# Expert down products of a fused attention and expert layer: full fp32 or three fp32r products of high and low parts

**Trace summary.** The page is one execution under the profiler, slowest core; times in us unless marked ns, Lnnn a source line. Parts: engine busy times, 40 slices in busy tenths (PEclk is TensorE's granted clock), DMA queues, the critical chain, the costliest instruction groups (busy, mean ns, idle before and its releaser), DMA issues.

```text
span 82.3 us, 1766 instructions; the slowest of 8 cores (81.5 to 82.3 us)
## 1 busy us (share of the span) xinstructions
PE 76.9 (93%) x651; PEld 61.1 (74%) x651; DVE 50.2 (61%) x125; ACT 50.1 (61%) x105; POOL 42.8 (52%) x46
## 2 busy tenths in 40 slices
PE   3999999999999999998999999999999999999900
PEld 1333577888658998896897897698969798989700
DVE  0088632849988759749848749575856491462060
ACT  4100389955356979599499399679797592132110
POOL 3038379999509945961941603991489025070000
PEclk9999999999999999999999999999999999999999
DMA  1978999999999999999610000000000000000001
GB/s 15 296 153 258 340 288 324 307 344 350 329 322 335 304 350 343 342 297 333 251 56 0 0 0 0 0 8 0 0 0 0 8 0 0 8 0 0 0 0 64
DMA packets 4439, 12.40 MB, mean 151 GB/s; under 512 B 496, under 2 KB 976, under 8 KB 4432
## 3 DMA queue, kind: packets, MB, share of 16 engines
q1 hardware_dynamic: 4288, 12.16, 45.9%
q10 hardware_dynamic: 144, 0.15, 0.6%
HBM read 12.17 MB, written 0.13 MB: 149 GB/s over the span
## 4 chain that ended last, share of the span: by engine, by line
PE 87%; DVE 5%; ACT 2%; issue 2%; POOL 1%; POOLq 0%
PE ps L526 14%; PE ps L480 12%; PE ps L429 10%; PE ps L334 8%; PE ps L336 7%; PE ps L335 7%; PE ps L446 6%; PE ps L471 3%; PE ps L494 3%; PE ps L456 3%; PE ps L380 2%; PE ps L390 2%; PE ps L384 2%; PE ps L344 2%; DVE probs L731 2%
## 5 line engine op out<-in xcount | busy, mean ns | idle before, releaser
L876 POOL TENSOR_TENSOR up_lo<-up_w,up_hi 128x704 fp32r<-128x704 f32 x16 | 26.9, 1705 | 20.9 <-ACT up_hi L633 20.9
L718 DVE TENSOR_REDUCE negmax<-ps 128x1 f32<-128x1024 f32 (+3 forms) x12 | 12.0, 1041 | 3.0 <-PE ps L434 3.0
L526 PE MATMUL ps<-zeros 128*128 128x512 bf16 x38 | 11.7, 470 | 1.3 <-POOL zeros L828 1.3
L633 ACT ACTIVATE up_hi<-up_w 128x704 fp32r<-128x704 f32 x16 | 12.4, 796 | 0.0
L480 PE MATMUL ps<-down_w,hid_t 128*128 128x256 f32 (+1 forms) x50 | 12.3, 379 | 0.0
L334 PE MATMUL ps<-up_hi,xo_hi 128*128 128x352 f32 x32 | 11.0, 345 | 0.0
L336 PE MATMUL ps<-up_hi,xo_lo 128*128 128x352 f32 x32 | 10.3, 322 | 0.0
L335 PE MATMUL ps<-up_lo,xo_hi 128*128 128x352 f32 x32 | 10.3, 321 | 0.0
L526 PEld LDWEIGHTS ps<-zeros 128*128 128x128 bf16 x38 | 4.3, 118 | 7.3 <-issue 4.1
L480 PEld LDWEIGHTS ps<-down_w,hid_t 128*128 128x128 f32 (+1 forms) x50 | 8.9, 190 | 0.9
L613 ACT ACTIVATE th<-ps 128x352 f32<-128x352 f32 (+1 forms) x10 | 4.3, 433 | 4.9 <-PE ps L336 3.0
(11 more groups left out here) (123 smaller groups left out, 149.9 us busy)
## 6 DMA issues: line engine op xcount, KB each, us to landing
up_w<-w SPq DMA_DIRECT2D x8, 704.0 KB, 14.5
down_w<-w SPq DMA_DIRECT2D x6, 384.0 KB, 15.0
probs<-xk SPq DMA_DIRECT2D x3, 256.0 KB, 5.5
down_w<-w SPq DMA_DIRECT2D x3, 256.0 KB, 11.6
up_w<-w SPq DMA_DIRECT2D x2, 352.0 KB, 8.3
x<-xk SPq DMA_DIRECT2D x1, 256.0 KB, 3.3
wraw<-wk SPq DMA_DIRECT2D x1, 256.0 KB, 6.9
wraw<-wq SPq DMA_DIRECT2D x1, 256.0 KB, 7.0
```

The source lines that it names most:

```text
L526: nc.tensor.matmul(bank(B_UP + 1), zeros[:, 0:P], zeros[:, :], start=True, stop=True)
L633: nc.scalar.activation(up_hi[:, u % 2, e], up_w[:, u % SLOTS, e], ACT.Copy).then_inc(s_uphi, 1)
L718: nc.vector.tensor_reduce(negmax[:, c, n[0]:n[-1] + 1], scored(s, c), axis=X, op=ALU.max, negate=True).then_inc(s_max, 1)
L876: pool.tensor_tensor(out=up_lo[:, u % 2, e], in0=up_w[:, u % SLOTS, e], in1=up_hi[:, u % 2, e].bitcast(F32), op=ALU.subtract).then_inc(s_u ...
```

**Old kernel.**

| What | Value |
|---|---|
| median of 3 runs | 84.86 us (84.52 to 85.2) |
| the profiled execution's own time | 84.55 us |
| its span | 82.3 us, slowest of 8 cores (81.5 to 82.3) |
| TensorE (PE) busy | 76.9 us, 93% |
| VectorE (DVE) busy | 50.2 us, 61% |
| ScalarE (ACT) busy | 50.1 us, 61% |
| GpSimd (POOL) busy | 42.8 us, 52% |
| chain that ended last | PE 87%, DVE 5%, ACT 2%, issue 2%, POOL 1% |
| down products (line 480) in that chain | 12% |
| zero products (line 526) in that chain | 14% |
| ACT busy between 15 and 65 us, by stretches of 5 us | 38.7 of 50 us |
| last instruction of PE ends, output's store is issued | 78.37 us, 80.19 us |

**Computes.**

```python
def reference(x, ...):                      # x: 1 x 1024 x 256
    xn = layernorm(x)
    s = attention(xn)                       # 8 heads, two causal softmaxes of 16 dims each: o1 - lam * o2,
                                            # RMS-normed by head, scaled, @ Wo
    g = silu(ffn(xn))
    return x + s * g

def ffn(x):                                 # T x 256, 16 experts of 176 hidden columns, 4 of them per token
    cw = routing_weights(sigmoid(x @ gate_w.T))                # T x 16, zero for experts not chosen
    h = silu(einsum('td,edh->teh', x, w1)) * einsum('td,edh->teh', x, w3)
    y = einsum('teh,ehd,te->td', h, w2, cw)
    z = silu(x @ sw1) * (x @ sw3) @ sw2     # the shared expert, 352 hidden columns
    return y + z
```

**Modification.** Down products are computed from high and low fp32r parts, as the up products are: `split_down` on ScalarE rounds the down weights' high part and on GpSimd subtracts for the low part; the transposed hidden values are rounded to `hid_hi` by ScalarE, and VectorE subtracts for `hid_lo` (`hidden_low`); TensorE then makes three products per chunk of 128 hidden columns, 25 chunks in all. The raw up weights have five places, not seven. The masks and some small buffers lie in tiles that are free at the time. Ten groups of three zero products become groups of two, all ahead of `queries`. VectorE normalises tiles 4 and 7, which ScalarE and GpSimd did. `output` is the last product of TensorE, behind the last down product, and VectorE reads it from PSUM, with no copy by ScalarE. The orders of all engines are new; that of VectorE is left out below, in which `hidden_low u` stands one to four parts ahead of the hidden values or maxima that follow it. Products into the bank that `hid_lo` is computed from also wait for `hidden_low`.

```diff
-SLOTS = 7
+SLOTS = 5
...
-WARM = [8] + 10 * [3]
+WARM = [8] + 10 * [2]
...
-NORM = {0: "pool", 1: "act", 2: "pool", 3: "act", 4: "act", 5: "pool", 6: "act", 7: "pool"}
+NORM = {0: "pool", 1: "act", 2: "pool", 3: "act", 4: "dve", 5: "pool", 6: "act", 7: "dve"}
...
     "pe": listed("""
-        zeros 0, zeros 1, zeros 2, zeros 3, zeros 4, x_transposed 0, zeros 5, zeros 6, zeros 7, zeros 8, queries, x_transposed 1,
-        x_transposed 2, up 0 0, x_transposed 3, x_transposed 4, x_transposed 5, x_transposed 6, x_transposed 7, logits, zeros 9, keys 0 0,
-        keys 0 1, keys 1 0, keys 1 1, zeros 10, up 0 1, scores 0, values_in 0, up 1 0, up 1 1, values_in 1, values_in 2, hidden_t 0, scores
-        1, transpose 0 0, up 2 0, up 2 1, values_in 3, down 0, hidden_t 1, scores 2, transpose 0 1, up 3 0, up 3 1, transpose 1 0, down 1,
-        transpose 1 1, scores 3, hidden_t 2, up 4 0, up 4 1, hidden_t 3, down 2, transpose 2 0, scores 4, transpose 2 1, up 5 0, up 5 1,
-        transpose 3 0, down 3, hidden_t 4, up 6 0, up 6 1, transpose 3 1, down 4, transpose 4 0, scores 5, transpose 4 1, up 7 0, up 7 1,
-        weighted_sum 0 0, hidden_t 5, weighted_sum 0 1, transpose 5 0, down 5, hidden_t 6, weighted_sum 1 0, weighted_sum 1 1, up 8 0,
-        variance, up 8 1, hidden_t 7, down 6, spread, hidden_t 8, down 7, output 0, output 1, down 8
+        zeros 0, zeros 1, zeros 2, zeros 3, zeros 4, zeros 5, x_transposed 0, zeros 6, zeros 7, zeros 8, zeros 9, zeros 10, queries,
+        x_transposed 1, x_transposed 2, x_transposed 3, up 0 0, x_transposed 4, logits, x_transposed 5, x_transposed 6, x_transposed 7, up 0
+        1, keys 0 0, keys 0 1, keys 1 0, keys 1 1, up 1 0, up 1 1, hidden_t 0, scores 0, up 2 0, values_in 0, up 2 1, values_in 1, scores 1,
+        transpose 0 0, up 3 0, hidden_t 1, up 3 1, values_in 2, values_in 3, scores 2, transpose 0 1, up 4 0, transpose 1 0, up 4 1, down 0,
+        transpose 1 1, scores 3, transpose 2 0, up 5 0, hidden_t 2, down 1, up 5 1, transpose 2 1, down 2, hidden_t 3, scores 4, hidden_t 4,
+        down 3, up 6 0, up 6 1, transpose 3 0, down 4, transpose 3 1, hidden_t 5, scores 5, weighted_sum 0 0, transpose 4 0, up 7 0, up 7 1,
+        transpose 4 1, down 5, up 8 0, hidden_t 6, up 8 1, transpose 5 0, down 6, hidden_t 7, weighted_sum 0 1, weighted_sum 1 0,
+        weighted_sum 1 1, hidden_t 8, variance, down 7, down 8, spread, output 0, output 1
     """),
     "act": listed("""
...
+        wk_parts, own, normalise 1, normalise 3, lambda, queries, normalise 6, x_transposed 0, logits, wv_parts, x_transposed 1, tanh 0,
+        split_up 1 0, split_up 1 1, keys 0 0, split_down 0, split_up 2 0, keys 0 1, keys 1 0, keys 1 1, split_up 2 1, tanh 1, hidden_t 0,
+        split_down 1, split_up 3 0, exponentials 0 0, exponentials 0 1, tanh 2, split_up 3 1, values_in 0, values_in 1, split_up 4 0,
+        split_up 4 1, transpose 0 0, exponentials 1 0, hidden_t 1, exponentials 1 1, split_up 5 0, tanh 3, values_in 2, values_in 3,
+        split_up 5 1, transpose 0 1, exponentials 2 0, exponentials 2 1, transpose 1 0, tanh 4, split_up 6 0, transpose 1 1, split_down 2,
+        transpose 2 0, exponentials 3 0, hidden_t 2, exponentials 3 1, split_down 3, transpose 2 1, tanh 5, split_down 4, hidden_t 3,
+        split_up 6 1, split_up 7 0, hidden_t 4, exponentials 4 0, exponentials 4 1, transpose 3 0, tanh 6, transpose 3 1, split_up 7 1,
+        hidden_t 5, split_up 8 0, split_down 5, exponentials 5 0, transpose 4 0, split_up 8 1, tanh 7, transpose 4 1, exponentials 5 1,
+        split_down 6, hidden_t 6, tanh 8 0, tanh 8 1, split_down 7, transpose 5 0, split_down 8, hidden_t 7, hidden_t 8
     """),
...
     "pool": listed("""
-        root 0, normalise 0, root 1, normalise 2, root 2, own, normalise 5, normalise 7, wk_lo, set_apart 1, wv_lo, set_apart 3, bf_masks,
-        split_up 1 0, set_apart 2, split_up 1 1, split_up 2 0, split_up 2 1, split_up 3 0, split_up 3 1, set_apart 0, split_up 4 0, split_up
-        4 1, split_up 5 0, split_up 5 1, split_up 6 0, split_up 6 1, split_up 7 0, split_up 7 1, split_up 8 0, split_up 8 1, heads_root
+        root 0, normalise 0, root 1, normalise 2, root 2, own, normalise 5, wk_lo, set_apart 3, set_apart 1, split_up 1 0, split_up 1 1,
+        bf_masks, wv_lo, split_up 2 0, split_up 2 1, set_apart 0, split_down 0, set_apart 2, split_up 3 0, split_up 3 1, split_up 4 0,
+        split_down 1, split_up 4 1, split_up 5 0, split_up 5 1, split_up 6 0, split_down 2, split_down 3, split_down 4, split_up 6 1,
+        split_up 7 0, split_up 7 1, split_down 5, split_up 8 0, split_up 8 1, split_down 6, split_down 7, split_down 8, heads_root
     """),
 }
...
-        hid_t = sb("hid_t", [P, 2, 3, P])
+        hid_hi = sb("hid_hi", [P, 2, 3, P], F32R)
+        hid_lo = sb("hid_lo", [P, 2, 3, P], F32R)
+        down_hi = sb("down_hi", [P, 2, 3, E], F32R)
+        down_lo = sb("down_lo", [P, 2, 3, E], F32R)
...
-        masks = sb("masks_sb", [P, M_ALL])
+        masks = at_b[:, 0:2].rearrange("p j g h b t -> p (j g h b t)")[:, 0:M_ALL]
...
             def down(u):
-                pe.wait_ge(s_tc, TURN["hidden_t", u] + 1)
-                pe.wait_ge(d_down[u], 32 if u == UNITS - 1 else 16)
+                pe.wait_ge(s_hidlo, u + 1)
+                pe.wait_ge(s_downlo, u + 1)
                 if u == 0:
                     pe.wait_ge(s_tc, TURN["values_in", NT // 2 - 2] + 1)
                 for n, (c, m) in enumerate(chunks(u)):
-                    last = nc.tensor.matmul(bank(B_ACC, E), hid_t[0:m, u % 2, n], down_w[0:m, CHUNK0[u] + n], start=u == 0 and n == 0,
-                                            stop=m == LAST)
+                    last = three(bank(B_ACC, E), hid_hi[0:m, u % 2, n], hid_lo[0:m, u % 2, n], down_hi[0:m, u % 2, n], down_lo[0:m, u % 2, n],
+                                 u == 0 and n == 0, m == LAST)
                 last.then_inc(s_down, 1)
...
+            def split_down(u):
+                act.wait_ge(d_down[u], 32 if u == UNITS - 1 else 16)
+                if u >= 2:
+                    act.wait_ge(s_down, u - 1)
+                n = sum(rows == P for _, rows in chunks(u))
+                last = nc.scalar.activation(down_hi[:, u % 2, 0:n], down_w[:, CHUNK0[u]:CHUNK0[u] + n], ACT.Copy)
+                if u == UNITS - 1:
+                    last = nc.scalar.activation(down_hi[0:LAST, u % 2, 2], down_w[0:LAST, CHUNK0[u] + 2], ACT.Copy)
+                last.then_inc(s_downhi, 1)
...
-            def wo_copy():
-                act.wait_ge(s_so, 1)
-                nc.scalar.activation(so, bank(1, E), ACT.Copy).then_inc(s_soc, 1)
...
+            def hidden_low(u):
+                dve.wait_ge(s_tc, TURN["hidden_t", u] + 1)
+                n = sum(rows == P for _, rows in chunks(u))
+                last = nc.vector.tensor_tensor(hid_lo[:, u % 2, 0:n].rearrange("p n r -> p (n r)"), bank(B_T, n * P),
+                                               hid_hi[:, u % 2, 0:n].rearrange("p n r -> p (n r)").bitcast(F32), ALU.subtract)
+                if u == UNITS - 1:
+                    last = nc.vector.tensor_tensor(hid_lo[0:LAST, u % 2, 2], ps[0:LAST, B_T * BANK + 2 * P:B_T * BANK + 3 * P],
+                                                   hid_hi[0:LAST, u % 2, 2].bitcast(F32), ALU.subtract)
+                last.then_inc(s_hidlo, 1)
...
             dve.wait_ge(s_gth, 1)
             link(nc.vector.scalar_tensor_tensor(gate, gate_th, 1.0, bank(B_ACC, E), ALU.add, ALU.mult))
-            dve.wait_ge(s_soc, 1)
-            link(nc.vector.tensor_tensor(gate, gate, so, ALU.mult))
+            dve.wait_ge(s_so, 1)
+            link(nc.vector.tensor_tensor(gate, gate, bank(1, E), ALU.mult))
             nc.vector.tensor_tensor(result, gate, raw(0), ALU.add).then_inc(s_res, 1)
...
+            def split_down(u):
+                pool.wait_ge(s_downhi, u + 1)
+                n = sum(rows == P for _, rows in chunks(u))
+                last = pool.tensor_tensor(out=down_lo[:, u % 2, 0:n], in0=down_w[:, CHUNK0[u]:CHUNK0[u] + n],
+                                          in1=down_hi[:, u % 2, 0:n].bitcast(F32), op=ALU.subtract)
+                if u == UNITS - 1:
+                    last = pool.tensor_tensor(out=down_lo[0:LAST, u % 2, 2], in0=down_w[0:LAST, CHUNK0[u] + 2],
+                                              in1=down_hi[0:LAST, u % 2, 2].bitcast(F32), op=ALU.subtract)
+                last.then_inc(s_downlo, 1)
```

More of the change, by code:

```diff
@@ L123 @@
+        down 3, up 6 0, up 6 1, transpose 3 0, down 4, transpose 3 1, hidden_t 5, scores 5, weighted_sum 0 0, transpose 4 0, up 7 0, up 7 1,
+        transpose 4 1, down 5, up 8 0, hidden_t 6, up 8 1, transpose 5 0, down 6, hidden_t 7, weighted_sum 0 1, weighted_sum 1 0,
+        weighted_sum 1 1, hidden_t 8, variance, down 7, down 8, spread, output 0, output 1
     """),
     "act": listed("""
-        lambda, own, normalise 1, normalise 3, normalise 4, normalise 6, queries, wk_parts, wv_parts, x_transposed 0, x_transposed 1,
```

(47 more changed lines are left out.)

**Estimate beforehand.** The prediction took TensorE to bound the kernel. Gains of 1.7 us (down products), 0.8 us (zero products) and 0.3 us (earlier tiles), less 0.9 us for late splits, made 1.9 us less: 83.0 us, range 80.9 to 85.2 us.

**Effect.** The kernel now needs 1.7% more time.

The changed kernel is slower: 86.32 us against 84.78 us, a ratio of 1.0171 (95% interval 1.009 to 1.0251). Forecast were 83.0 us, with a range of 80.9 to 85.2 us. In some executions some of the cores show a lower granted clock than the others and the time is some per cent longer; all times and ratios here are of executions without that.

A forecast was written before the change was run, and what follows sets the result against it.

The forecast's parts named there:

- TensorE bounds the kernel: Whole kernel: TensorE is busy from 1.3 us until the tail, and other engines' delays mostly hide behind it.
- The three products save 1.7 us: Down products on TensorE: 25 chunks take 9.0 us as three fp32r products instead of 10.7 us in fp32.
- Zero products and earlier tiles: TensorE: ten zero products fewer, two groups among the keys, gain 0.8 us; normalised tiles coming earlier gain 0.3 us.
- the sum: Forecast for the whole kernel: 1.7 + 0.8 + 0.3 - 0.9 = 1.9 us less, 83.0 us.
- Output last: Tail: root and spread leave the way to the last down product, normed heads and output stay behind it; counted zero.
- GpSimd has room for 15.5 us: Helpers: GpSimd waited 20.9 us for ScalarE's high parts, so the 15.5 us of added down-weight splitting fits.
- late splits: TensorE waiting on late splits or the extra step to the low hidden part: a charge of 0.9 us.
- The way to the other side: Middle: ScalarE and GpSimd set the pace, eight units wait 0.5 us each, 4 us, giving 86.1 us; slower: chance 0.16.

**Why the prediction was wrong.**

The main cause of the measured loss (86.32 us against 84.78 us, ratio 1.0171): short operations of VectorE whose inputs lie in SBUF stand still (are held) until a subtraction that GpSimd has begun is over (1.01 us for one of 0.22 us), and the change brought more such subtractions (15.0 us more) and, with its new orders, set old and new ones beside operations that TensorE's next scores wait for. Delaying four of GpSimd's subtractions by a wait each, with all work kept, took the changed kernel from 86.32 us (ratio to the kernel before 1.0171) to 84.50 us (0.9938). With the first three of these waits it was 84.92 us (1.0011); they took away most or all of the holds at the lambda values, the routing weights and the first combination, and the fourth took one away that had then come up at the second. Only the subtraction behind the fourth wait is one that the change added; the other three, of the key, value and up weights, are in the kernel before too, at other times. In the profiled executions the first scores start at 24.0 us with the four waits and at 25.1 us without, and TensorE's last product ends at 79.6 and at 80.8 us. So these holds cost about 2% of the time, more than the whole loss; without them, and with one of 0.56 us in the routing and one of 0.38 us at the squares left, the changed kernel is 0.6% faster than the kernel before, which keeps its own hold of 1.2 us.

- *TensorE bounds the kernel and the other engines' delays mostly hide behind it.* It looked true of the kernel before, where TensorE was idle for 1.5 us up to its last product, though 11.7 us of its work were products of zeros that can stand in for waits. It is false of the changed one, with 7.3 us idle and 8.4 us of zeros. This is the step that failed: the share of a busy engine before was carried over to a kernel in which the helpers had 28 us more to do and TensorE 3.4 us less, and the delays of VectorE came through.
- *The three products save 1.7 us, all on the path.* TensorE's products did get shorter, by a little less: three chunks of 128 hidden columns take 1.15 us and took 1.30 us, which is 1.3 us over all 25. That all of it would reach the end did not come true. With the fp32 products put back in the new orders the kernel took 85.83 us (ratio 1.0104, the changed kernel 1.0171), so the three products, with their splits, gave nothing that these intervals show.
- *Zero products and earlier tiles give 1.1 us.* With ten zero products fewer and nothing else the kernel before took 85.80 us (ratio 1.0111): on five cores the span was 80.8 to 81.4 us, some 1 us less, but on three it was 82.2 to 83.2 us, since VectorE's routing there met GpSimd's subtractions. On four of the five nothing was held by more than 0.2 us, where each core of the kernel before has one operation held by 1.2 us, and the fifth, with that hold, started its first scores no earlier than the same core before (22.39 and 22.37 us). So even there the 0.8 us for the zero products isn't shown; nor does any run test the 0.3 us for the earlier tiles. A term for held operations was in no part of the sum.
- *Output last is worth nothing.* From the end of the last down product to the issue of the store it was 1.8 us and is 3.2 us, 1.4 us more, and the spread and the output product (0.44 and 1.13 us on TensorE) moved from ahead of that product to behind it. That agrees with zero within 0.2 us; no run tested it by itself.
- *GpSimd has room for 15.5 us, ScalarE for 7.2 us; 0.9 us are charged for late splits.* The loads came out at 15.0 and 7.0 us (and 4.9 us of VectorE for the 4 us estimated), and GpSimd did have room: it could wait 2.6 us more at one place, at a price of 0.26 us on TensorE. What failed is that a price was put on late splits only. TensorE's waits in the changed kernel end with VectorE, at the keys (0.65 us), the first combination (1.27 us), the squares (0.40 us), and VectorE was late since GpSimd was busy, not since a result of GpSimd came late. With GpSimd's low part of the down weights left out the ratio was 1.0052, and of these waits the last two had shrunk or gone.
- *The way to the other side: ScalarE and GpSimd at nine tenths set the pace, 86.1 us.* The time came close (86.32 us) by luck, the mechanism was another: between 15 and 65 us ScalarE was busy for 41.5 and GpSimd for 38.5 of 50 us, and the two waits of TensorE that end with GpSimd lie before 8.3 us.

The Trainium skill, page "SBUF — State Buffer", section "Who interferes with whom", states that a VectorE instruction with two SBUF inputs contends with a GpSimd instruction that reads SBUF, over a port pair that the two share and that is locked exclusively, and that the order of issue decides who blocks. The traces agree: 1.01 us for an operation of 0.22 us, ending with the subtraction, and 0.17 us for a one-input reciprocal inside the same subtraction. The same section says that copies and `tensor_scalar` can enter modes that take both ports and so contend too, and the held scaling of 16 columns (1.25 instead of 0.23 us) fits that; no run here shows which mode it ran in.

What stays open: which of the new orders' moves make up the rest. The new orders with fp32 products are 1.0% behind the kernel before with holds of 0.93 and 1.04 us in their routing, but no run freed those alone. Nor did any run free the kernel before of its hold of 1.2 us. On the four cores on which the kernel before, with ten zero products fewer, had nothing held, the spans were 80.8 to 81.1 us; those of the changed kernel with four waits, two of its holds left, are 81.6 to 82.7 us. So the ratio of 0.9938 does not show that three products in the new orders beat full fp32 once both are free of holds. Nor was a better place for the splits in the orders of before looked for; where I put them it took 89.62 us.

**What to carry to other kernels.**

Before giving GpSimd more element-wise work on SBUF, list VectorE's short operations with SBUF operands on the way to TensorE's next product, and look for the same line with two durations in the trace (0.22 and 1.01 us here): the excess is a hold, and in these traces it lasted until GpSimd's instruction was over, however short VectorE's own. Where GpSimd has slack, let it wait on the semaphore that VectorE raises behind such an operation; four waits were worth 2.3% here. A wait of the same kind ahead of a split that the root of the variance stood behind cost 1.0% instead (1.0111 with it, 1.0011 without). And compare the cores of one run: with equal clocks and different spans, look for something that hangs on alignment, as here.

**What the runs showed of the hardware that was not expected.**

- A hold depends on which of the two starts first, within tenths of a microsecond: in the kernel before with fewer zero products the same routing operation took 0.17 us on core 1 and 1.65 us on core 4, and the spans were 80.9 and 83.2 us at granted clocks of 0.988 and 1.000.
- Less work can make the slowest core slower: ten zero products fewer gave 85.80 us for 84.82 us.
- A chunk as three fp32r products of 256 columns costs 0.38 us and in fp32 0.43 us (1.15 and 1.30 us for three chunks); the first product of a unit starts 0.20 us ahead of the second, the others 0.12 us apart.
